# A fused attention and mixture kernel: three score buffers in PSUM, two attention steps and one filler product per round of TensorE, the gates of Q by way of DRAM

### What does this kernel compute?

```python
x = x + attn_a(layernorm(x))      # one circulant map per element, from sums over all tokens
x = x + ffn(layernorm(x))         # 8 experts of rank 16, the best 2 by a softmax
x = x + attn_b(layernorm(x))
x = x + ffn(layernorm(x))

# attn_b: 16 heads of 64
q, k = l2norm(split(x_norm @ Wq)), l2norm(split(x_norm @ Wk));  v = split(x @ Wv)
res  = sigmoid((q @ k.T - 0.29514) * 15.0)
mod  = res * (q @ gq)[..., :, None] * (k @ gk)[..., None, :]
out  = merge(mod @ v) @ Wo + bo
```

### Which lines change?

The scores get three buffers in turn (`pA`, `pB`, `pP1`); the sums of a block get one bank (`pS`), and all fillers share the one other bank of `pP2` (`pF`). TensorE goes by pairs of steps: the scores of two steps, the sums of two steps, then one filler: half of a projection (four matmul pairs), or the sums of squares, or the gates, or the transpose of a job, or a part of a row tile's output product or ffn. The fillers stand in a table by pair: a chunk of a projection takes two pairs, and every job of chunks two pairs more; they end at pair 140 (`P0 = 141`), and then a row tile takes 8 pairs. The gates of Q are now small products beside those of K, are scaled on GpSimd, and go with the inverse norms to DRAM, from which SyncE loads them for each block, spread over 64 rows, into `gqs(b)`; the matmul with `gq2rep` and the copy of its result go. The matmul of Wo's bias row goes, and GpSimd adds the bias to the loaded rows (`bo_add`). The residual rows get one more slot and are loaded earlier, and VectorE copies the ffn's first product out of PSUM before the gate (`d_h_copy`).

```diff
+    def score_ps(i):
+        return (pA, pB, pP1)[i % 3]
+
+    pS = pP2[:, 0:512]
+    pF = pP2[:, 512:1024]
+
...
+    CHUNK_AT, SQ_AT, GATE_AT, TURN_AT = {}, {JPRE: 1}, {JPRE: 2}, {2: 0, 3: 0}
+    slot = 3
+    for n_ in range(PRE, NCH):
+        j_, c_ = CHUNKS[n_]
+        CHUNK_AT[n_] = slot
+        slot += 2
+        if c_ == 0 and j_ >= JPRE + 2:
+            SQ_AT[j_ - 1], GATE_AT[j_ - 1], TURN_AT[j_ - 2] = slot, slot + 1, slot + 1
+            slot += 2
+    SQ_AT[NJ - 1], GATE_AT[NJ - 1], TURN_AT[NJ - 2] = slot + 1, slot + 2, slot + 2
+    TURN_AT[NJ - 1] = slot + 5
+    SCALE_AT = {n_: TURN_AT[j_] + 5 + c_ + (4 if j_ == 3 else 0)
+                for n_, (j_, c_) in enumerate(CHUNKS) if j_ >= 2}
+
+    def turn_ps(j):
+        o = 256 if j == 3 else 128
+        return pF[0:32, o:o + 128]
+
+
+    def before(at, p):
+        return sum(q < p for q in at.values())
 
...
     KIN = 12
-    WO_STEPS = {3: (0, 1, 2), 4: (3, 4, 5), 5: (6,), 6: (7, 8),
-                8: (0, 1), 9: (2, 3), 10: (4, 5), 11: (6, 7, 8)}
-
+    P0 = 141
...
+        def bo_add(k):
+            g.wait_ge(ffD_ld[xdslot(k)], 16 * (k // 4 + 1) if k < TC - 1 else 16)
+            g.tensor_tensor(xdrow(k), xdrow(k), bo_all, ALU.add).then_inc(wo.bo, 1)
+
...
+        def load_gate(b):
+            if b >= 2:
+                y.wait_ge(at.ev, b - 1)
+            j = 2 * (b // 2) + 1 if b < 2 * HP else b % HP + 2 * HP
+            c = b % 2 if b < 2 * HP else b // HP - 2
+            for a in range(2):
+                y.dma_start(out=gqs(b)[64 * a:64 * a + 64, :],
+                            in_=AP(drn, 4096 * j + 2048 + 1024 * a + 512 * c,
+                                   [[0, 64], [1, 512]])).then_inc(at_g[b % 2], 16)
+
+        y.wait_ge(lnC.app, TC)
+        y.wait_ge(lnC.mm, TC)
...
-                elif n > PRE:
-                    t.wait_ge(pr.ce, n - PRE)
+                elif n >= PRE:
+                    bank_free(CHUNK_AT[n])
                 elif 4 <= n < PRE:
...
-        def bank_free(sums, turns, gates):
-            t.wait_ge(pr.cl, sums)
-            t.wait_ge(pr.te, turns)
-            if gates:
-                t.wait_ge(at.ge, gates)
-
-        def job_sums(j, turns, gates):
-            kind, hp = JOBS[j]
-            if j == 0:
-                t.wait_ge(su.g, SETUP_G)
-                t.wait_ge(ffB.we, TC)
-                t.wait_ge(wf.acc, 2 * DC)
-            else:
-                bank_free(j, turns, gates)
+        def bank_free(p):
+            t.wait_ge(pr.ce, sum(q + 1 < p for q in CHUNK_AT.values()))
+            t.wait_ge(pr.cl, JPRE + before(SQ_AT, p))
+            t.wait_ge(pr.gr, JPRE + before(GATE_AT, p))
+            if p > 0:
+                t.wait_ge(pr.te, 2 + before(TURN_AT, p))
+
...
+        def job_gate(j):
+            gsel = gk2 if JOBS[j][0] == "K" else gq2
+            n0 = END[j] - job_tiles(j) // 4
+            for tc in range(job_tiles(j)):
+                n = n0 + tc // 4
+                tok = slice(128 * (tc % 4), 128 * (tc % 4) + 128)
+                mm = t.matmul(pF[:, 32 + 2 * tc:32 + 2 * tc + 2],
+                              chunk_dst(n)[:, tok], gsel[:, 0:2], start=True, stop=True)
+            mm.then_inc(pr.sg, 1)
...
+        def kq_pair(p):
+            if p == 0:
+                bank_free(0)
+                job_turn(2)
+                job_turn(3)
+            for n in range(PRE, NCH):
+                if CHUNK_AT[n] == p:
+                    chunk(n, range(0, 4))
+                elif CHUNK_AT[n] + 1 == p:
+                    chunk(n, range(4, 8))
+            for j in range(JPRE, NJ):
+                if SQ_AT[j] == p:
+                    bank_free(p)
+                    job_sq(j)
+                if GATE_AT[j] == p:
+                    bank_free(p)
+                    job_gate(j)
+                if TURN_AT[j] == p:
+                    bank_free(p)
+                    job_turn(j)
+
...
         def scores(i):
             b, sc = i // TC, i % TC
             hp, q0 = block_at(b)
-            ps = psab(i)
+            ps = score_ps(i)
             if i in SCALED:
                 t.wait_ge(pr.nm, SCALED[i])
+            if i >= 3:
+                t.wait_ge(at.sg, i - 2)
             for a in range(2):
...
         def key_sums(i):
             b, sc = i // TC, i % TC
             hp, _ = block_at(b)
-            if sc == 0 and b >= 2:
-                t.wait_ge(at.ev, b - 1)
+            t.wait_ge(at.sg, i + 1)
+            if sc == 0 and b >= 1:
+                t.wait_ge(at.ev, b)
+            if sc == 0 and b % 2 == 0 and b < 2 * HP:
+                t.wait_ge(pr.vs, hp + 1)
             for a in range(2):
-                mm = t.matmul(pP1[64 * a:64 * a + 64, 512 * (b % 2):512 * (b % 2) + 512],
+                mm = t.matmul(pS[64 * a:64 * a + 64, :],
                               act1[:, 1024 * sc + 128 * hp + 64 * a:
                                    1024 * sc + 128 * hp + 64 * (a + 1)],
                               RB[:, 1024 * (i % 4) + 512 * a:
...
-        def gate_q(b):
-            _, q0 = block_at(b)
-            if b <= 2 * HP:
-                bank_free(SUMMED[TC * b + 12], TURNED[TC * b + 12], b)
...
             tc, nn = f // 2, f % 2
-            if j < HP:
-                return (by_columns if tc < KIN else t.matmul)(
-                    ps, colT[:, T * j + 128 * tc:T * j + 128 * (tc + 1)],
-                    Wb1[:, 1024 * j + 512 * nn:1024 * j + 512 * (nn + 1)],
-                    start=(j == 0), stop=False)
             return (by_columns if tc < KIN else t.matmul)(
-                ps, ones_row[0:1, 0:128], brow[0:1, 512 * nn:512 * (nn + 1)],
-                start=False, stop=True)
+                ps, colT[:, T * j + 128 * tc:T * j + 128 * (tc + 1)],
+                Wb1[:, 1024 * j + 512 * nn:1024 * j + 512 * (nn + 1)],
+                start=(j == 0), stop=(j == HP - 1))
...
+        def ff_pair(w, r):
+            if r in (0, 1, 3, 4) and w < KIN:
+                f = 2 * w + r // 3
+                if r == 0:
+                    t.wait_ge(wo.ev, f)
+                    if w == 0:
+                        bank_free(P0)
+                        t.wait_ge(wl.bWo, 16)
+                        t.wait_ge(at.ev, 16)
+                    if w == 8:
+                        t.wait_ge(at.ev, 24)
+                    if w >= 2:
+                        t.wait_ge(ffD.he, w - 1)
+                    if w >= 3:
+                        t.wait_ge(ffD.oe, 2 * (w - 2))
+                if r == 3:
+                    t.wait_ge(wo.ev, f)
+                    t.wait_ge(ffD.xe, w)
+                for j in range(4 * (r % 3), 4 * (r % 3) + 4):
+                    mm = wo_mm(f, j, pF)
...
+            if r == 6 and w >= 2:
+                t.wait_ge(ffD.we, w - 1)
+                t.wait_ge(ffD.he, min(w, KIN))
+                ffn_o_mm(w - 2, pF, 0, by_columns).then_inc(ffD.om, 1)
+            if r == 7 and w >= 2:
+                t.wait_ge(ffD.oe, 2 * (w - 2) + 1)
+                ffn_o_mm(w - 2, pF, 1, by_columns).then_inc(ffD.om, 1)
 
...
+        scores(0)
+        for p in range(16 * TC):
+            scores(2 * p + 1)
+            if 2 * p + 2 < 32 * TC:
+                scores(2 * p + 2)
+            if p >= 1:
+                key_sums(2 * p - 2)
+                key_sums(2 * p - 1)
+            if p < P0:
+                kq_pair(p)
+            elif p < P0 + 8 * (KIN + 2):
+                ff_pair((p - P0) // 8, (p - P0) % 8)
+        key_sums(32 * TC - 2)
+        key_sums(32 * TC - 1)
...
+        def job_gate(j):
+            v.wait_ge(pr.sg, j + 1)
+            if j > JPRE:
+                v.wait_ge(pr.tr, j)
+            elif j >= 2:
+                v.wait_ge(pr.rt, j)
+            v.tensor_copy(half(graw, j, 32)[:, 0:2 * job_tiles(j)],
+                          pF[:, 32:32 + 2 * job_tiles(j)]).then_inc(pr.gr, 1)
...
+        def d_h_copy(k):
+            v.wait_ge(ffD.hm, k + 1)
+            if k >= 1:
+                v.wait_ge(ffD.tw, k)
+            v.tensor_copy(d_hs(k), d_h(k)).then_inc(ffD.he, 1)
+
...
         def gated_sums(b):
             _, o = block_at(b)
+            v.wait_ge(at_g[b % 2], 32 * (b // 2 + 1))
             v.wait_ge(at.av, TC * (b + 1))
-            v.drain()
-            v.tensor_tensor(colT[:, o:o + 512], pP1[:, 512 * (b % 2):512 * (b % 2) + 512],
-                            gqs, ALU.mult).then_inc(at.ev, 1)
-            v.drain()
...
```

More of the change, by code:

```diff
@@ L469, in job_root @@
                                    ALU.pow)
-            root.then_inc(pr.rt, 1)
+            if JOBS[j][0] == "K":
+                root.then_inc(pr.rt, 1)
+            else:
+                in_order(root)
+        def job_gate(j):
+            g.wait_ge(pr.gr, j + 1)
+            m = job_tiles(j)
+            raw = half(graw, j, 32)[:, 0:2 * m].rearrange("p (t a) -> p t a", a=2)
+            root = AP(rr.ap().tensor, 32 * (j % 2), [[64, 128], [1, m], [m, 2]])
             if JOBS[j][0] == "K":
@@ L493, in square @@
```

(231 more changed lines are left out.)

199 lines of the change are left out of this document (50 added, 149 removed).

### Where does the old version spend its time?

One profiled execution on the slowest core, in us unless ns is written; L12 is line 12 of the kernel. 1 busy time (PEld: TensorE's weight loads), 2 busy tenths in 40 slices (PEclk: granted clock), 3 DMA queues, 4 the chain that ended last, 5 costly groups with the idle time before them and its releaser, 6 DMA issues.

```text
span 1032.7 us, 19082 instructions; the slowest of 8 cores (1026.9 to 1032.7 us)
## 1 busy us (share of the span) xinstructions
PE 910.2 (88%) x6374; PEld 374.5 (36%) x6374; DVE 402.8 (39%) x763; ACT 679.7 (66%) x736; POOL 337.7 (33%) x407
## 2 busy tenths in 40 slices
PE   4589978878999878799999999998999999998885
PEld 2354543334444434333333333332333333332222
DVE  5743010155665640334333333332444435342135
ACT  4640021235555546488989988989888888889942
POOL 3334000155566553665455655451000000000000
PEclk9999988989999999899999999999999999999997
DMA  7699019013553520241222153222021211111012
GB/s 224 167 164 55 5 43 230 3 41 103 150 157 125 161 103 2 68 99 28 58 64 60 45 92 80 67 74 63 22 82 43 77 48 62 63 42 42 1 62 82
DMA packets 35411, 81.48 MB, mean 79 GB/s; under 512 B 13555, under 2 KB 14067, under 8 KB 34294
## 3 DMA queue, kind: packets, MB, share of 16 engines
q1 hardware_dynamic: 19142, 68.70, 22.2%
q0 software_dynamic: 16176, 11.57, 8.5%
HBM read 73.72 MB, written 17.57 MB: 88 GB/s over the span
## 4 chain that ended last, share of the span: by engine, by line
PE 62%; ACT 14%; issue 7%; DVE 6%; DMA 4%; DVEq 3%; POOL 2%; ACTq 0%; SPq 0%; POOLq 0%
PE pP L631 14%; PE pP L1021 11%; ACT xt L1557 10%; PE pA L1008 6%; PE pB L1008 5%; PE pA L836 5%; PE pP L771 3%; PE pB L852 2%; PE pP L624 2%; DVEq L1170 2%; DMA xt<-x 2%; PE pA L820 1%; PE pB L820 1%; PE pB L710 1%; PE pA L710 1%
## 5 line engine op out<-in xcount | busy, mean ns | idle before, releaser
L1557 ACT ACTIVATE xt<-pB 128x1024 bf16<-128x1024 f32 x256 | 266.0, 1039 | 32.9 <-PE pB L1008 26.9
L1557 ACT ACTIVATE xt<-pA 128x1024 bf16<-128x1024 f32 x256 | 265.9, 1039 | 29.6 <-PE pA L1008 22.0
L1021 PE MATMUL pP<-xt,act 128*64 128x512 bf16 x1024 | 208.3, 403 | 0.7 <-ACT xt L1557 0.7
L631 PE MATMUL pP<-fmA,Wb 128*64 128x512 bf16 x768 | 116.6, 383 | 3.7 <-DVE act L1318 3.7
L1008 PE MATMUL pA<-act,act 64*128 64x512 bf16 x512 | 100.4, 386 | 18.3 <-ACT xt L1557 11.7
L1008 PE MATMUL pB<-act,act 64*128 64x512 bf16 x512 | 100.3, 386 | 8.4 <-ACT xt L1557 7.8
L1021 PEld LDWEIGHTS pP<-xt,act 128*64 128x64 bf16 x1024 | 56.1, 106 | 116.9 <-issue 116.9
L468 POOL TENSOR_TENSOR rr<-rr,mhalf 128x16 f32<-128x16 f32 (+1 forms) x24 | 91.5, 3811 | 21.2 <-DVE rr L1291 20.5
L344 POOL TENSOR_SCALAR veps<-mvD 128x1 f32<-128x1 f32 x16 | 3.5, 218 | 286.9 <-DVE mvD L1171 286.9
L492 POOL TENSOR_TENSOR handle<-act 128x512 bf16<-128x512 bf16 x48 | 49.9, 1039 | 124.0 <-DVE act L1318 83.5
L1318 DVE TENSOR_SCALAR act<-pP,qkb 128x512 bf16<-128x512 f32 x48 | 35.9, 748 | 85.9 <-PE pP L631 85.1
(11 more groups left out here) (193 smaller groups left out, 1211.9 us busy)
## 6 DMA issues: line engine op xcount, KB each, us to landing
xt<-x SPq DMA_DIRECT2D x32, 512.0 KB, 5.7
xb<-xt SPq DMA_DIRECT2D x16, 512.0 KB, 6.5
xt<-rn SPq DMA_DIRECT2D x16, 512.0 KB, 5.8
xt<-rn SPq DMA_DIRECT2D x32, 256.0 KB, 3.9
xt<-xb SPq DMA_DIRECT2D x16, 512.0 KB, 3.5
y<-xt SPq DMA_DIRECT2D x16, 512.0 KB, 2.6
act<-bWk SPq DMA_DIRECT2D x8, 512.0 KB, 5.3
act<-bWq SPq DMA_DIRECT2D x8, 512.0 KB, 4.6
```

What stands on the lines that cost most here:

```text
L631: mm = t.matmul(ps[64 * h:64 * h + 64, :], lhsT[:, 64 * h:64 * h + 64], rhs, start=start, stop=stop)
L1021: mm = t.matmul(pP1[64 * a:64 * a + 64, 512 * (b % 2):512 * (b % 2) + 512], act1[:, 1024 * sc + 128 * hp + 64 * a: 1024 * sc + 128 * hp + ...
L1557: s.activation(RB[:, 1024 * (i % 4):1024 * (i % 4) + 1024], psab(i)[:], AF.Sigmoid, bias=-THRESH * SHARP, scale=SHARP).then_inc(at.sg, 1)
```

### How fast was the old version?

| | before |
|---|---|
| time, median of 3 runs | 1036.42 us (1034.39 to 1039.62) |
| the profiled execution | 1034.41 us, its span 1032.7 us |
| TensorE matmul busy | 910.2 us (88%), 6374 instructions |
| ScalarE busy | 679.7 us (66%), of which the 512 sigmoids 531.9 us |
| VectorE, GpSimd busy | 402.8 us (39%), 337.7 us (33%) |
| chain of waits that ended last | TensorE 62%, ScalarE 14%, issue 7%, VectorE 6%, DMA 4% |

### Faster or slower?

New time over old: 0.9553, so faster.

The changed kernel took 990.7 us (median, 988.71 to 991.65) against 1036.42; the ratio, over runs of both kernels, is 0.9553, with a 95% interval of 0.9517 to 0.9589. It lies in the range given, 7 us above the figure of 984. Every kernel time here is a median of executions in the faster of two states; in the slower one the cores of one die or of both show a lower granted clock.

What follows compares the result with a forecast made beforehand. The prediction took the 512-step attention loop as bound by TensorE and ScalarE taking turns at being late. Savings of 26 us in projections, 26 in the rest and 1 to 2 in the tail, about 53, gave 984 us, range 966 to 1004.

Steps and rivals of the forecast that it cites:

- The third buffer lets ScalarE run on: Attention loop: with a third score buffer ScalarE continues while TensorE is at the filler; no separate size given.
- 2.0 us for two steps with a filler: Attention loop: two scores 0.56 us, two sums 0.48 and four filler pairs 0.96, 2.0 instead of 2.18.
- 287 us forecast for the projection stretch: Projections: 96 pairs at 2.0 us, 48 waits of 0.2 and 45 pairs at 1.88, where 282 steps took 313.
- 0.2 us a chunk for the shared bank: Filler bank: VectorE empties it 1.63 us after the filler's start, TensorE wants it after about 1.5; 0.2 us added.
- the bank was the danger: Single filler bank: 0.25 us wait in each of 256 pairs would add 64 us, near 1047; slower had chance 0.04.
- 223 us for the rest: Loop after projections: 115 pairs at 1.88 us plus waits for 14 row tiles, where the steps before took 249.
- the forecast pace of 0.94 us: Attention steps without fillers: 0.94 us a step, taken as ScalarE's own pace, 1.88 for two steps.
- 0.5 us a tile that was allowed for waits: Loop after projections: 0.5 us of waits for each of 14 row tiles, inside the 223 us.
- The bias products leave 1 to 2 us of the tail: Tail: the bias products were to take 1 to 2 us off it.
- its 1.11 us a step: Projection stretch before the change: 282 steps with fillers at 1.11 us each took 313 us.
- Forecast 26 + 26 + 1 to 2 us: Savings: 26 us in projections, 26 in the rest of the loop, 1 to 2 in the tail; about 53 in all.
- the 249 worked out from two windows: Loop after projections, before the change: 182 steps at 1.12 us and 48 at 0.94 took 249 us.

### Why was the prediction right, and where its sum was off?

**The main cause.** The loop was set by TensorE's round of scores, sums and filler, and that round became shorter: two steps with a whole filler take 1.95 us from scores to scores where the rows of before give 2 x 1.09, as TensorE turns between products in row halves and products in column halves twice in two steps and no longer four times. A third score buffer let ScalarE run on meanwhile. The loop went from 557.9 to 510.6 us. With the four attention products of a pair put back into the old order alone (scores, sums, scores, sums), the kernel took 1012.8 us instead of 990.7: the saved turns are 22 us of the 46. The other half stays with the old order. About 13 us of it are products that left TensorE (an estimate, worked out below), and for the rest no run has a price. The Trainium skill, TensorEngine Tiling (Array Packing), Key Properties, says that a change of the tiling mode drains TensorE; the trace agrees, with 0.31 us from scores (row halves) to sums (column halves) where two scores in a row are 0.22 apart.

**"The third buffer lets ScalarE run on."** Right, and a stronger condition than the prediction made it: with two buffers and the pairs kept, the kernel took 1036.3 us, as before, with 44 us of TensorE's waits for ScalarE and 46 of ScalarE's for TensorE. The parts of the gain do not add up: the saved turns show only with the third buffer. What that buffer alone would do for the old order was not run.

**"2.0 us for two steps with a filler."** 1.95 us; and 287 us forecast for the projection stretch, 287.8 measured, from 313.2. It came out by its parts too: for the 96 pairs with a projection the sum had 201.6 us with their waits, and they took 203; for the 45 others 84.6, and they took 84.

**"0.2 us a chunk for the shared bank."** The wait was undersized: a pair at a chunk's border takes 0.44 us more (2.39 us) at most borders and 0.33 us in the mean of the 48, some 16 us in all where 9.6 were forecast, and TensorE's waits at fillers and sums of squares that are put down to issue add to 13.7 us. The term left out was the way back. The prediction set VectorE's end against the moment at which TensorE wants the bank; in the pair read, VectorE was done 0.06 us before that moment, and the next filler started 0.46 us after VectorE's end. The saving of 0.05 us on each of the 96 pairs covered most of it. That the bank was the danger is shown: with the filler cut in two and only one step of attention between two fillers, the kernel took 1073.6 us, slower than before. There too the next filler starts 0.46 us after VectorE is done. TensorE waits at that place for four semaphores in a row, and whether that is the reason for the 0.46 us was not tried.

**"223 us for the rest."** 222.8 measured, but that it agrees is luck: it was not by the way that was worked out. The steps from 320 to 480 took 149.7 us, the forecast pace of 0.94 us with almost nothing of the 0.5 us a tile that was allowed for waits. The first 38 took 44.8 us, 9 us more than at that pace, most of it in two waits: ScalarE lost 3.0 us behind a transfer of inverse norms that VectorE waited for, and 4.4 us since a root on GpSimd stood behind a bias that waited for its rows. These chains are read from the trace; no run took them away. On ScalarE's pace the Trainium skill, ScalarE: Activation LUTs, What ACT_TABLE_LOAD costs, gives 186 ns and 0.833 ns a column for a sigmoid with immediate scale and bias, 1039 ns at 1024 columns as an estimate, and the trace before agrees, with lengths of 1018 to 1141 ns and a mean of 1039. By the 93 ns of overlap that the page states, two of them would start 946 ns apart, as an estimate; in the trace of the change most start 0.90 to 0.92 us apart, and the measurement decides. So 0.94 us is a mean step and not the sigmoid's own pace: it holds the row tiles' small activations and some later scores.

**"The bias products leave 1 to 2 us of the tail."** This is the step that failed. The tail, from the last sigmoid's start to the end, became 5.1 us longer (44.7 to 49.8; 44.0 to 47.9 in the median of the eight cores). The prediction counted what left TensorE and not where the work went: on GpSimd the bias of tiles 13 to 15 stood behind the norm of the tile before, and VectorE waited 3.4 to 4.0 us for each. With these three additions put ahead of the tail, it took 44.0 us (42.8 in the median) and the kernel 984.8. TensorE's granted clock in the last 50 us of the changed kernel was 0.71 in the mean, so it was partly at the lower level. In the run with the additions ahead it was 0.79: the order on GpSimd alone brought the time back and part of the clock with it, and how much of the 5.8 us is waiting and how much is clock was not taken apart.

**What the sum left out.** The products that went were priced only in the tail. With 72 matmul pairs more in the loop the kernel took 1006.5 us and the loop 17.3 us more, 0.24 us for each (0.18 to 0.26 by the two groups of four cores), so the 32 gate and 24 bias products that the change took out of the loop are about 13 us of its gain, 10 to 14, by an estimate from that run. The prediction had them inside its 1.11 us a step without naming them.

**The sum.** Forecast 26 + 26 + 1 to 2 us; measured 25.4 + 21.9 - 5.1 in the profiled executions, 42 us together; the medians of the runs lie 46 us apart, and 53 were forecast. The second figure is lower because the stretch of before took 244.7 us and not the 249 worked out from two windows; the rest of the gap is the tail.

### What carries over to other kernels?

Read what one round of the busiest engine costs from start to start, and look in it for turns between kinds of work: two of a kind in a row saved 0.115 us a turn here, but only because a third buffer let the reader of the results run on. When one bank serves every filler, the work between two of them must be as long as the hand-over, and the way back belongs to it: here TensorE started 0.46 us after VectorE's end. When a small operation moves to an idle engine, look at what stands before it in that engine's fixed order: 2.35 us of bias on an engine that was idle 61% of the time cost 5 us of the tail.

### What did the runs show of the hardware that was not expected?

A matmul pair of 512 columns more cost 0.24 us in the mean of this loop (0.18 to 0.26 by the two groups of four cores). Even in steps 320 to 480, where ScalarE is busy without a break, the 20 pairs more of ten row tiles took 3.6 us (153.3 instead of 149.7): TensorE had less slack there than a ScalarE without a break suggests. The sigmoid's shown length grows from 1.02 to 1.46 us over the last 40 us of the loop, in which it never waits, while its starts stay 0.90 us apart, so its busy time there is no measure of its pace.
